# A decoder layer with top-2 experts: the gating moved into the cross steps, and index tables with one gather and one scatter per expert tile

**Trace summary.** One profiled execution on the slowest core, in us unless ns is written; L12 is line 12 of the kernel. 1 busy time (PEld: TensorE's weight loads), 2 busy tenths in 40 slices (PEclk: granted clock), 3 DMA queues, 4 the chain that ended last, 5 costly groups with the idle time before them and its releaser, 6 DMA issues. The chain is left out here.

```text
span 892.2 us, 19659 instructions
## 1 busy us (share of the span) xinstructions
PE 749.6 (84%) x5662; PEld 619.9 (69%) x5663; DVE 555.2 (62%) x2198; ACT 488.3 (55%) x1518; POOL 389.4 (44%) x562
## 2 busy tenths in 40 slices
PE   4799999999999989999999999988973379999400
PEld 4588888888888878887888878767541158888300
DVE  4356786776867767777777778657758432212186
ACT  5466767667676766656666566566536023333113
POOL 0065645535455374645636456394615700000371
PEclk9889999999999999999999999989996579999755
DMA  7584565764658775475764756647248545556476
GB/s 216 140 223 121 144 190 125 194 169 122 185 128 227 197 200 147 99 168 134 174 146 108 165 136 158 189 104 197 66 137 329 200 125 162 165 163 168 126 220 213
DMA packets 76931, 146.71 MB, mean 164 GB/s; under 512 B 13667, under 2 KB 38723, under 8 KB 75619
## 3 DMA queue, kind: packets, MB, share of 16 engines
q1 hardware_dynamic: 67346, 122.08, 52.3%
q0 software_dynamic: 4480, 14.68, 5.0%
q10 hardware_dynamic: 5040, 9.18, 2.7%
HBM read 65.37 MB, written 36.24 MB: 114 GB/s over the span
## 5 line engine op out<-in xcount | busy, mean ns | idle before, releaser
L714 ACT ACTIVATE probs<-probs,neg_max 112x224 f32<-112x224 f32 (+1 forms) x512 | 229.2, 450 | 65.3 <-DVE neg_max L801 64.1
L906 POOL TENSOR_TENSOR probs<-probs,recip 112x448 f32<-112x448 f32 x128 | 118.8, 933 | 161.0 <-DVE recip L818 161.0
L801 DVE CUSTOM_DVE_ANT_0 probs<-score_bank,late_bias 112x224 f32<-112x224 f32 (+1 forms) x384 | 126.3, 366 | 85.3 <-PE turn_bank L520 83.3
L903 POOL TENSOR_TENSOR probs<-probs,recip 112x112 f32<-112x112 f32 (+1 forms) x256 | 113.2, 466 | 134.6 <-DVE recip L818 134.6
L423 PE MATMUL proj_bank<-src_x,weights 128*128 128x224 f32 x1152 | 153.7, 286 | 7.2 <-DVE weights L693 4.2
L423 PEld LDWEIGHTS proj_bank<-src_x,weights 128*128 128x128 f32 x1152 | 141.7, 199 | 9.4 <-issue 5.6
L520 PE MATMUL turn_bank<-ident,probs 112*112 112x112 f32 x896 | 130.6, 262 | 10.1 <-DVE probs_t L728 3.5
L728 DVE COPY probs_t<-turn_bank 112x448 f32<-112x448 f32 (+1 forms) x192 | 107.3, 559 | 1.4 <-PE turn_bank L520 1.3
L423 PE MATMUL proj_bank<-experts,xt 128*128 x420 | 106.6, 404 | 0.7 <-DVE xt L1472 0.7
L520 PEld LDWEIGHTS turn_bank<-ident,probs 112*112 112x112 f32 x896 | 93.4, 134 | 14.9 <-issue 6.0
L508 PE MATMUL score_bank<-stack 96*112 96x224 f32 (+1 forms) x512 | 98.8, 275 | 5.1 <-DVE neg_max L801 5.0
(11 more groups left out here) (131 smaller groups left out, 1105.6 us busy)
## 6 DMA issues: line engine op xcount, KB each, us to landing
stack<-qk SPq DMA_DIRECT2D x384, 112.0 KB, 2.3
sorted_rows<-in_x SPq DMA_DIRECT2D x7, 1280.0 KB, 6.9
rows_x<-sorted_rows SPq DMA_DIRECT2D x35, 256.0 KB, 3.1
product_rows<-y_out ACTq DMA_DIRECT2D x35, 256.0 KB, 3.4
raw_expert<-in_experts SPq DMA_DIRECT2D x8, 1024.0 KB, 9.5
values<-values_next SPq DMA_DIRECT2D x32, 224.0 KB, 3.5
x_rows<-rows SPq DMA_DIRECT2D x15, 448.0 KB, 3.4
nat_x<-in_x SPq DMA_DIRECT2D x8, 448.0 KB, 4.1
```

The source lines that it names most:

```text
L714: last = nc.scalar.activation(probs[:, r, qt, 0:w], probs[:, r, qt, 0:w], ACT.Exp, bias=neg_max[:, r, qt:qt + 1], scale=-1.0, accum_out=ro ...
L801: last = nc.vector.tensor_tensor_reduce(probs[:, r, qt, 0:w], score_bank[n % 2][0:T, qt * S:qt * S + w], bias[:, qt, 0:w], -SCALE, -MASKED ...
L903: last = nc.gpsimd.tensor_tensor(probs[:, r, qt, 0:w], probs[:, r, qt, 0:w], recip[:, r, qt:qt + 1].broadcast_to((T, w)), ALU.mult)
L906: last = nc.gpsimd.tensor_tensor(probs[:, r], probs[:, r], recip[:, r, :].rearrange("p (a b) -> p a b", b=1).broadcast_to((T, NT, S)), ALU ...
```

**Timings so far.**

| what | value |
|---|---|
| median of 3 runs | 895.33 us |
| the profiled execution's own time | 893.98 us |
| span of its profile | 892.2 us |
| busy: PE / DVE / ACT / POOL | 84% / 62% / 55% / 44% |
| granted TensorE clock, mean | 0.924 |
| busy tenths of PE in the last eight of 40 slices | 7 9 9 9 9 4 0 0 |
| DMA traffic | 146.71 MB, mean 164 GB/s |

**Task.**

```python
# x: (8, 224, 512); ctx: (8, 750, 512); 16 heads of 32
x = layernorm(x + self_attention(x))        # softmax(QK^T/sqrt(32) + prior_lambda * gaussian_mask) V
x = layernorm(x + cross_attention(x, ctx))  # causal mask: only the first 224 rows of ctx count
# the experts: We (8, 512, 512), be (8, 512), Wg (8, 512), bg (8,)
xf = x.reshape(-1, 512)                     # 1792 tokens
gate_logits = xf @ Wg.T + bg
topk_vals, topk_idx = top_k(gate_logits, 2)
gate_w = softmax(topk_vals)
all_out = einsum('nd,ehd->neh', xf, We) + be
sel = take_along_axis(all_out, topk_idx[:, :, None], axis=1)
out = layernorm(x + sum(sel * gate_w[:, :, None], axis=1).reshape(x.shape))
```

**Patch.** The experts' part works in two groups: batches 0 to 5, and batches 6 and 7. A batch's rows are transposed straight from SBUF and gated three cross steps later, inside the steps, as two tiles of 112 tokens. Each group has its own places, rounded up to whole tiles of 128: 28 tiles for the first, 14 for the second (42 in all, where there were 35). Matmuls of one-hot matrices turn the places into tables of the row behind each place, and for each expert tile one gather brings its rows from the normalised rows in DRAM and one scatter puts its products at their tokens. Only the first group's table stands ahead of the first product; the second group is gated between the products. The bias of an expert is added where a product is copied out. The combination of the first twelve token tiles begins at expert tile 32. The weights of experts 1 to 7 are split during steps 1 to 5, 11 and 12, stored in DRAM as both parts (2 MB for an expert), and loaded again from step 15 on. The loop over steps 10 to 13 is written out. Tiles in SBUF and the slots of some pieces are moved to fit.

```diff
-ST = 2 * TOKENS // P + NE - 1
...
-EARLY = 8
-GROUPS = ((0, EARLY), (EARLY, MT))
-FOURS = ((0, 4), (4, 8), (8, 12), (12, 14))
...
+FIRST = 6
+GATE_TILES = ((0, NT * FIRST), (NT * FIRST, NT * B))
+MOE_TILES = tuple((2 * T * (hi - lo) + NE * (P - 1)) // P for lo, hi in GATE_TILES)
+MOE_AT = (0, MOE_TILES[0])
+MT = sum(MOE_TILES)
+ST = P
+Y_ROWS = 2 * TOKENS + 1
+COMBINE_AT = MOE_AT[1] + 4
+ROWS_BEHIND = B + 3
+X_RING, Y_RING, CX_RING, CY_RING = 4, 3, 7, 4
 ROOT = float(HD) ** 0.5
...
-        sorted_dram = nc.dram_tensor("sorted_rows", (ST * P, D), F32).ap()
-        products_dram = nc.dram_tensor("product_rows", (ST * P, D), F32).ap()
...
+        split_dram = nc.dram_tensor("split_experts", (NE - 1, P, 2, KC, D), F32).ap()
+        y_dram = nc.dram_tensor("y_rows", (Y_ROWS + MT * P, D), F32).ap()
...
+def rows_turned_in(i):
+    return isinstance(i, int) and B + 3 <= i
...
+        def pe_turn_rows(pe, b, f):
+            if f == 0:
+                pe.wait_ge(rows_normed, B + b + 1)
+            if b < 5:
+                pe.wait_ge(qk_lo, (b + ROWS_BEHIND) * 4 + 3 + f)
+            elif b == 5:
+                pe.wait_ge(rows_added, 2 * (B + 5) + f + 1)
+            elif b == 6:
+                pe.wait_ge(biased, head(STEPS - 1, H - 2 + f))
+                pe.wait_ge(index_step, 2)
+            else:
+                pe.wait_ge(y_lo, 2 * (b - 1) + f + 1)
+            for cc in range(2):
+                for t in range(NT):
+                    last = nc.tensor.transpose(rows_bank(b, f)[:, cc * S + t * T:cc * S + t * T + T],
+                                               rows[:, t, (2 * f + cc) * P:(2 * f + cc + 1) * P], ident[0:T, 0:T])
+            last.then_inc(y_turned, 1)
+        def logits_bank(b):
...
+        def pe_logits(pe, b):
+            pe.wait_ge(y_lo, 2 * b + 2)
+            if b == 0:
+                pe.wait_ge(gate_lo, 1)
+            else:
+                pe.wait_ge(logits_added, b)
+            if b < FIRST - 1:
+                pe.wait_ge(att_lo, 2 * (b + ROWS_BEHIND))
+            elif b == FIRST:
+                pe.wait_ge(rows_added, 2 * STEPS)
+            for t in range(NT):
+                last = run(three_passes(logits_bank(b)[0:T, t * NE:t * NE + NE], lambda hl, c: x2t(b)[:, hl, c, t * T:t * T + T],
+                                        lambda hl, c: gate_w[:, hl, c, :]))
+            last.then_inc(logits_full, 1)
...
+        def pe_rank(pe, g):
+            lo, hi = GATE_TILES[g]
+            tiles = hi - lo
+            ranks, counts = rank_spot(g)
+            pe.wait_ge(tables_ready, 2)
+            pe.wait_ge(chosen_ready, hi // NT)
+            nc.tensor.matmul(ranks, before[:, :], chosen[:, lo * NE:hi * NE], start=True, stop=False)
+            for t in range(1, tiles):
+                nc.tensor.matmul(ranks[:, t * NE:], ones[:, :], chosen[:, lo * NE:(hi - t) * NE], start=False, stop=t == tiles - 1)
+            for t in range(lo, hi):
+                last = nc.tensor.matmul(counts, ones[:, :], chosen[:, t * NE:t * NE + NE], start=t == lo, stop=t == hi - 1)
...
+        def pe_index(pe, g):
+            pairs = 2 * (GATE_TILES[g][1] - GATE_TILES[g][0])
+            pe.wait_ge(row_hot_ready, g + 1)
+            pe.wait_ge(tokens_step, 3 * g + 3)
+            if g:
+                pe.wait_ge(rows_added, 2 * STEPS)
+            else:
+                pe.wait_ge(biased, head(STEPS - 1, H - 1))
+            for n in range(pairs):
+                last = nc.tensor.matmul(index_spot(g), row_hot[g][:, n, :], tokens[g][:, n, :, :].rearrange("p j w -> p (j w)"),
+                                        start=n == 0, stop=n == pairs - 1)
+            last.then_inc(index_full, 1)
...
+        def split_of(i):
+            if not isinstance(i, int):
+                return i - 1, i + 2, 0
+            if 1 <= i <= 5:
+                return i - 1, i + 2, 0
+            if i in (B + 3, B + 4):
+                return i - B + 2, i - B - 2, 1
+            return None
...
+        def load_split(sp, i, c):
+            u, e, n = split_of(i)
+            if c >= 2 or not (isinstance(i, int) and u == 0):
+                sp.wait_ge(split_out[c % 2], u * 32 + c // 2 * 16)
+            src = a["experts"][bass.ds(e, 1), :, c, :].rearrange("a p d -> p (a d)")
+            sp.dma_start(raw_stages[n][:, c % 2, 1, :], src).then_inc(split_in[c % 2], 16)
+        def store_split(sp, i, c):
+            u, e, n = split_of(i)
+            sp.wait_ge(split_lo[("dve", "pool")[c % 2]], u * 2 + c // 2 + 1)
+            dst = split_dram[bass.ds(e - 1, 1), :, :, c, :].rearrange("a p h d -> p (a h) d")
+            sp.dma_start(dst, stages[n][:, c % 2, :, :].bitcast(F32)).then_inc(split_out[c % 2], 16)
...
+        def rows_split(eng, b, f, is_act):
+            ps = rows_bank(b, f)[:, 0:2 * S].rearrange("p (c n) -> p c n", c=2)
+            if is_act:
+                eng.wait_ge(y_turned, 2 * b + f + 1)
+                if b:
+                    eng.wait_ge(logits_full, b)
+                act_split(eng, x2t(b)[:, 0, 2 * f:2 * f + 2, :], ps, None).then_inc(y_hi, 1)
+            else:
+                eng.wait_ge(y_hi, 2 * b + f + 1)
+                dve_split(x2t(b)[:, 1, 2 * f:2 * f + 2, :], ps, None, x2t(b)[:, 0, 2 * f:2 * f + 2, :]).then_inc(y_lo, 1)
...
+            if i == STEPS - 1:
+                sp.wait_ge(qk_full, 4 * STEPS)
+                sp.wait_ge(v_full, 2 * STEPS)
                 load_expert(sp, 1)
+                load_expert(sp, 2)
...
+            if not nxt:
+                load_expert(sp, 4)
+                sp.wait_ge(x_turned, 2 * STEPS)
+                sp.wait_ge(c_turned, 2 * B)
+                load_expert(sp, 5)
...
+            sp.wait_ge(logits_full, FIRST)
+            for n in range(2):
+                sp.wait_ge(split_out[n], 32 * (NE - 1))
+            load_expert(sp, 3)
             load_residual(sp, STEPS - 1, "cross")
+            sp.wait_ge(scored, head(STEPS - 1, H - 1))
+            sp.wait_ge(turned, head(STEPS - 1, 13))
+            sp.dma_start(be_rows[:, :, :], a["expert_bias"].rearrange("(a e) d -> a e d", a=1).broadcast_to((P, NE, D))).then_inc(be_in, 16)
             store_rows(sp, STEPS - 2, "cross")
-            load_tiles(sp, 3)
...
+            sp.wait_ge(index_ready, 1)
+            sp.wait_ge(ends_ready, 2)
+            load_expert(sp, 6)
             sp.wait_ge(o_full, 2 * STEPS)
...
-            for t in range(MT):
-                sp.wait_ge(scattered[t], 32)
-                sp.dma_start(rows_x[:, s, :], sorted_dram[bass.ds(j * P, P), :]).then_inc(rows_in[s], 16)
...
-            def product(j, s):
-                e = pe.value_load(expert_of[0:1, bass.ds(j, 1)], min_val=0, max_val=NE - 1)
-                pe.wait_ge(m_lo, MT + j + 1)
-                if not isinstance(j, int) or j >= 2:
-                    pe.wait_ge(y_copied, j - 1)
-                run(three_passes(proj_bank[s][:, :], lambda hl, c: xt[:, s, hl, c, :],
-                                 lambda hl, c: experts[:, bass.ds(e, 1), hl, c, :])).then_inc(product_full, 1)
...
+        def pe_turn_x(pe, j):
+            pe.wait_ge(rows_in[j % X_RING], 16 * (j // X_RING + 1))
+            if j < 2:
+                pe.wait_ge(*copies(STEPS - 1, H - 2 + j))
+            else:
+                pe.wait_ge(xt_lo, j - 1)
+            for c in range(KC):
+                last = nc.tensor.transpose(turn_bank[j % 2][:, c * P:c * P + P], rows_x[:, j % X_RING, c * P:c * P + P], ident[:, :])
+            last.then_inc(xt_turned, 1)
+        def pe_product(pe, j):
+            if j in MOE_AT:
+                pe.wait_ge(ends_ready, 2 * MOE_AT.index(j) + 2)
+            e = pe.value_load(expert_of[0:1, j:j + 1], min_val=0, max_val=NE - 1)
+            if j == 0:
+                for which in ("dve", "pool"):
+                    pe.wait_ge(w_lo[which], lo_count(len(JOBS) - 1, which))
+                pe.wait_ge(experts_ready, 6)
+            if j < MOE_TILES[0]:
+                wait_alone(pe, (experts_ready, e + 1))
+            elif j == MOE_AT[1]:
+                pe.wait_ge(experts_ready, NE)
+            pe.wait_ge(xt_lo, j + 1)
+            if j < 2:
+                pe.wait_ge(att_lo, 2 * STEPS - 1 + j)
+            else:
+                pe.wait_ge(y_copied, j - 1)
+            run(three_passes(value_bank[j % 2][:, :], lambda hl, c: xt[j % 2][:, hl, c, :],
+                             lambda hl, c: experts[:, bass.ds(e, 1), hl, c, :])).then_inc(product_full, 1)
...
         def pool_experts(pool):
-            pool.wait_ge(filler_in, 16 * (B - 1))
-            pool.wait_ge(placed, 1)
-            for n in range(len(LOADS)):
-                pool.wait_ge(acc_in[n], 64 if n == 4 else 16)
-            for t in range(MT):
+            def gather(j):
+                if j == 0:
+                    pool.wait_ge(rows_stored, 16 * (B + FIRST))
+                    pool.wait_ge(turned, head(STEPS - 1, H - 1))
+                    pool.wait_ge(pv_done, group(STEPS - 1, 2))
```

(178 more changed lines are left out.)

1025 lines of the change are left out of this document (478 added, 547 removed).

**Predicted.** The tail was taken as a chain of serial stages, the cross steps as TensorE-bound (busy 39.1 of 40 us). Terms -54 + 22 + 8 + 5 - 31 + 12 = -38 us gave 857 us, 8 in 10 between 836 and 878.

**Outcome.** The changed kernel takes 978.01 us (median of 4 runs, 972.18 to 982.12) against 895.46 us before: ratio 1.09, 95% interval 1.0858 to 1.0942. It is 82 us slower. The profiled execution took 980.41 us, its span is 978.4 us.

What follows compares the result with a forecast made beforehand.

Steps and rivals of the forecast that it cites:

- Cross steps and splitting: Cross steps: transposes and logits for early batches, plus the splits' DMA traffic, cost about 2 us a step, 12 us in all.
- The first product: Start of the tail: table ready about when attention ends, one gather must land, first product at 668 us, 54 us earlier.
- The rival in which the expert weights hold the first product: Before the first product: 14 MB more weights hold it until attention's end plus 50 us; part of about 905 us; slower 0.05.
- Seven more expert tiles: Products in the tail: seven more tiles at 3.2 us each cost 22 us.
- the work between the products: Between the products: turning, gating and ranking batches 6 and 7 costs TensorE about 8 us.
- Combining beside the products: Last ten expert tiles: VectorE needs about 3.8 us a tile against 3.2 us for a product, 5 us over ten tiles.
- The strongest rival of the prediction: Tail: weights delay the first product, and VectorE and GpSimd hold all 42 tiles to 4.2 us; about 905 us; slower 0.05.
- Behind the last product: End of the tail: scatter, loads, about six VectorE tiles, normalisation and store take about 26 us instead of 57, 31 saved.

**Why the prediction was wrong.**

**The main cause.** The change loses 82 us (978.0 against 895.5), and the runs put 76 of them down to two things, in both of which engines wait for each other by the order of instructions in their queues. With the splitting of the expert weights taken out of the attention steps and the deviation put ahead of the scatter in GpSimd's queue, the kernel took 902.2 us, 0.9% over the kernel before. Each alone: 931.6 us without the splitting (-46), 951.1 us with only the order of deviation and scatter turned round (-27). The 27 us are shown to be order, since no work was taken away. Of the 46, the 15 us in steps 11 and 12 are close to shown as well: they went when the same loads and stores were issued from ScalarE's queue, with one copy a slot later. The 29 us in the self steps are in part argued: neither the work nor the traffic of the splitting makes them alone. The prediction had summed the durations of work and looked for the limits of engines and bandwidth. It had hardly asked what each queue stands for when its turn comes.

**Cross steps and splitting, predicted +12 us, measured +64 us.** This is the step that failed most. The prediction took 2 us for each of six cross steps from TensorE's load and from the DMA share of 0.60, and did not look at the self steps at all. The share itself hardly moved: 0.60 before and 0.62 after in steps 1 to 5, where it was 0.48 with the splitting taken out, and 0.61 and 0.60 in steps 11 and 12. Steps 1 to 5 grew from 36.8 to 42.8 us each, steps 11 and 12 from 36.6 to 50. The price is not in the traffic alone: with all loads and stores and no work in between, steps 2 to 5 took 37.2 us at a DMA share of 0.70. It is not in the work alone: with all copies and subtractions and no transfers they took 37.8 us. By the traces it is in the coupling; work and traffic together without the waits was not run. The loads stood in SyncE's queue behind twelve stack transfers (they bring queries and keys to where the heads read them), ScalarE stood up to 6.9 us in front of its copy, 34.1 us in the self steps, with the next exponentials behind it; and the stores stood in SyncE's queue in front of the next stacks. With the copies three slots later the loads no longer held ScalarE, but the stores held SyncE 85 us and the kernel took 1012.7 us. In the kernel with the work and only the first two loads of each stage, one wait of ScalarE for such a load, 7.4 us, was left in step 11, and this step took 51.4 us instead of 41.7. With the transfers on ScalarE's queue steps 11 and 12 lost all of their excess (42.4 and 41.3 us), and the self steps none of theirs (42.5), ScalarE now waiting for late loads and for the subtractions. In which of the new waits of the self steps the 5.6 us lie was not separated.

Some 15 to 23 us of the later start of step 15 are not from the splitting: with it out, it began at 618 to 626 us against 603.2. The turning and gating of rows, for which the prediction had counted 12 us, are only in part of them: step 10, in which no row is turned, took 41 us instead of 36.7 also without the splitting. It holds the split of expert 0 and some small operations for tables, which the kernel before makes from step 14 on; whether they lengthen it was not tried.

The Trainium skill, "DMA: Bandwidth & Descriptors", section "Issuing engines are not separate DMA queues", says that transfers issued by several engines share the same 16 DMA engines, and that issuing from more of them saves only the time to issue. Here the measured gain is larger than that: steps 11 and 12 became 8 us shorter each when the same transfers were issued elsewhere, while two loads took 1.07 us to issue. By the lists of waits it is the time that other transfers stood behind a waiting one.

**The first product, predicted at 668 us, 54 us earlier; it came at 755.7 us, 33.5 later.** Seen from the start of step 15 the direction was right, 88.5 us instead of 119, a gain of 30.5 where 54 were counted. The prediction held that the table is ready when attention ends. In fact 24 operations of GpSimd of about 0.6 us each, which make the one-hot rows for that table, stood between them, 15.4 us from 722.7 to 738.1 us; made by one operation of VectorE of 5.4 us, the kernel took 968.9 us, and the stretch to the first product 79.0 us. After the table the first gather landed 8.7 us after its issue and the second 10.8 us. The first product stood behind the turning of the second tile in TensorE's queue, and so waited for the second gather, though its own rows had been split 2.6 us before it started. The gathers were issued while the expert weights were still being loaded (247 GB/s in that stretch), but that this is why they are late was not tried. The rival in which the expert weights hold the first product did not come: those that it waits for had landed by 714.2 us.

**Seven more expert tiles, predicted +22 us, and 8 us for the work between the products.** The first held: tiles with nothing between them followed each other every 3.2 us, as before. The second was 12 us: tiles 0 to 31 took 114.6 us, and 32 x 3.2 is 102.4.

**Combining beside the products, predicted +5 us, measured +40 us.** Tiles 32 to 41 took 72.5 us against 10 x 3.2. The prediction had 3.8 us of VectorE for a tile, and that work was sized well: VectorE was busy 34.7 us in that stretch. That this work, and not a wait, would set the time from one product to the next is what failed. What it missed is a loop through three queues. GpSimd's reciprocal deviation of a combined tile stands behind the scatter, which waits for the bias add; ScalarE's copy of the next rows stands behind the normalising, which waits for the deviation; and VectorE's split waits for that copy, with the next bias add behind it. One turn takes 8.65 us, and from the fourth of these ten tiles on each takes one turn. The strongest rival of the prediction had named 4.2 us a tile for all 42 tiles, from work. With the deviation ahead of the scatter the products came every 5.1 us, the ten tiles took 44.7 us, and the kernel 951.1 us. The 5.1 us are still above the 3.8 of the prediction: by the timeline the loop now spans two tiles. TensorE's granted clock in that stretch was 0.72 of 2.4 GHz with the loop, so a part of it went by at the lower level of 1.2 GHz, while TensorE was busy 49.8 of 72.6 us; with the one order turned round it was 0.97. A product of 12 matmuls took 4.6 to 5.5 us in the loop and 3.0 us with the order turned round; ScalarE's normalising and the copy behind it waited 7.36 us for the deviation and not for TensorE, so this fall was a consequence and not a cause.

The Trainium skill, "Trainium Architecture — The Big Picture", section "Inside one NeuronCore", says that each engine has its own instruction stream and that the engines meet only through semaphores. The loop shows in this trace what follows: none of its waits is wrong by itself, and only the order of two pieces in one stream closes it.

**Behind the last product, predicted 26 us, measured 35.5 us**, against 57 before. The gain was there, and a third smaller. The queue's order is a cause here too: the last scatter had landed at 949.3 us, but the loads of the last tiles were issued at 954.7 us, since in SyncE's queue they stood behind stores that waited for deviations and normalising. They landed 5 us later, and VectorE stood 9.9 us in all. This is read from the timeline and was not tried.

So the structure of the new tail is worth little by itself. In the kernel with the turned order and without the splitting it took, from the start of step 15, 84 us to the first product instead of 119, then 159 us of products instead of 113, and 37 us behind them instead of 57: 279.9 against 289 us, while the steps before it grew by 15 us. The 289 us of the kernel before contain the splitting of six experts, and the 279.9 contain none.

**What to carry to other kernels.**

Before work is moved into a stage that is full, write down for each queue what it stands for at that place, and what stands behind it: a load that is issued late, a store that waits for a computation, and a copy that waits for the load can cost far more than their durations, and moving one of them can only move the wait. Where several engines pass a tile on, look for a loop: follow one piece from engine to engine in program order, and if the path comes back to the same engine one tile later, its length, divided by the tiles that it spans, is the least time for a tile, whatever the engines' loads. Count for how many tiles the loop is closed before its price is multiplied. To tell traffic, work and waits apart, keep one and drop the other two, and run the two without the waits as well, which was not done here.

**What was not expected of the hardware.**

- Four loads of 256 KB and four stores of 512 KB in each of steps 1 to 5, whose DMA share without them was 0.48, cost these steps nothing when nobody stood for them: steps 2 to 5 took 37.2 us each, at a share of 0.70 in steps 1 to 5.
- One comparison of VectorE with 112 x 3072 elements took 5.40 us, 1.8 ns a column, where 512 columns of a subtraction took 0.69 us, 1.3 ns a column. GpSimd took 0.6 us for each 128 columns of the same comparison.
- Beside loads of expert weights, the first four gathers of 128 rows of 2 KB landed 8.7 to 11.2 us after their issue; between the products the median was 3.6 us.
